# Regrouped products and finer waits in an attention block, and a subtraction moved to GpSimd in a feed-forward

## The edit

In `ffn`, the fifth operation of the rounding of the input and of the hidden values goes from VectorE to GpSimd. Buffers for the shifted values come in twos, and the input of turn `b + 1` is rounded before the hidden values of turn `b`, with its turn and its evacuation half a turn earlier. The token sums, which GpSimd made in four large pieces, are made in 16, one at the end of each turn.

In `attention1`, `max_rows` and `ones_rows` have 128 partitions, and the maximum product reads 64 rows per head (62 of them zero) where it read two. The four `weigh` products and the `sums` stand together ahead of score round 1. ScalarE's evacuations of both go ahead of exp 1, the compacting DMA ahead of the row DMAs, the division by the sums behind the last `low`. The maxima wait for `qk_high`, not `qk_low`.

```diff
-            step = Steps(g, pool)
-            for n in range(4):
-                tiles = slice(n * NT // 4, (n + 1) * NT // 4)
-                lanes_of(step, g, XN[:, tiles], L16, L8, L4)
-                pairs_of(step, g, L4, L2, sums[:, tiles])
+            def unshift_x(b):
+                x_turned.wait(g, b - 1)
+                x_shifted.wait(g, b)
+                g.tensor_tensor(blocks(Xq[:]), blocks(bigx[:]), over(ccx[:], 32), ALU.subtract).then_inc(x_rounded.sem, 1)
+            unshift_x(0)
+            def turn(b, first, last):
+                if not last:
+                    unshift_x(b + 1)
+                for s in range(2):
+                    i = b * 2 + s
+                    h_turned.wait(g, i - 2)
+                    h_shifted.wait(g, i)
+                    g.tensor_tensor(pair(Hq, s), blocks(big[s][:]), over(cc[s][:], 32), ALU.subtract).then_inc(h_rounded.sem, 1)
+                step = Steps(g, pool, b, 12)
+                lanes_of(step, g, XN[:, bass.ds(b * TB, TB), :], L16, L8, L4)
+                pairs_of(step, g, L4, L2, sums[:, bass.ds(b * TB, TB)])
...
             def turn(b, first, last):
                 step = Steps(v, dve, b, PER)
                 step.base = step.base + WSTEPS + XSTEPS
+                if not last:
+                    round_x(step, b + 1)
                 for s in range(2):
                     i = b * 2 + s
                     gelued.wait(v, i)
-                    h_turned.wait(v, i - 2)
-                    pair = lambda ap: blocks(ap[:, 2 * s:2 * s + 2].rearrange("p t h -> p (t h)"))
-                    round_blocks(step, v, pair(H), pair(Hq), blocks(big[:]), am[:], cc[:])
-                    v.sem_inc(h_rounded.sem, 1)
-                    if s == 0 and not last:
-                        round_x(step, b + 1)
+                    h_rounded.wait(v, i - 2)
+                    round_blocks(step, v, pair(H, s), None, blocks(big[s][:]), am[:], cc[s][:])
+                    v.sem_inc(h_shifted.sem, 1)
...
-        MQ = [sb(f"max_rows{i}", [64, TOK], F32R) for i in range(2)]
-        onesr = sb("ones_rows", [64, P], F32R)
+        MQ = [sb(f"max_rows{i}", [P, TOK], F32R) for i in range(2)]
+        onesr = sb("ones_rows", [P, P], F32R)
...
                     for cc in range(2):
-                        rows = slice(32 * cc, 32 * cc + 2)
+                        rows = slice(DH * cc, DH * cc + DH)
                         mm = pe.matmul(pST[:, cc, at:at + w], onesr[rows, :], MQ[s.q % 2][rows, queries], start=False, stop=(at, kb) == rounds[-1])
...
                         if s.max and m == 0:
-                            qk_low.wait(pe, 2 * (r + 2) + 1)
+                            qk_high.wait(pe, 2 * (r + 2) + 1)
...
                         o_in.wait(pe, r - 2)
-                        weigh(before, (0, 1))
+                        weigh(before, range(TB))
+                    if s.sums:
+                        v_in.wait(pe, 2 * s.g + 1)
+                        sums(s.g - 1, 2 * ((q // 2 - 1) % 2))
                     score_round(s, 1)
...
-                    if not s.start:
-                        weigh(before, (2, 3))
-                    if s.sums:
-                        v_in.wait(pe, 2 * s.g + 1)
-                        sums(s.g - 1, 2 * ((q // 2 - 1) % 2))
```

More of the change, by code:

```diff
@@ L319, in round_blocks @@
     step.then(v.tensor_tensor(big, src, over(cc, 32), ALU.add))
-    step.then(v.tensor_tensor(dst, big, over(cc, 32), ALU.subtract))
+    if dst is not None:
+        step.then(v.tensor_tensor(dst, big, over(cc, 32), ALU.subtract))
 def bias_parts(step, v, row, rest, parts):
@@ L352, in ffn @@
         bias = sb("ffn_bias", [P, HID + P], BF16)
-        big = sb("ffn_big", [P, 2 * HID])
+        big = [sb(f"ffn_big{i}", [P, 2 * HID]) for i in range(2)]
+        bigx = sb("ffn_big_x", [P, TOK])
         am = sb("ffn_amax", [P, 32])
-        cc = sb("ffn_magic", [P, 32])
+        cc = [sb(f"ffn_magic{i}", [P, 32]) for i in range(2)]
+        ccx = sb("ffn_magic_x", [P, 16])
         Xq = sb("ffn_xq", [P, TOK], BF16)
@@ L361, in ffn @@
         NT = NB * TB
-        L16, L8, L4, L2 = (sb(f"ffn_lanes{n}", [P, NT // 4, n]) for n in (16, 8, 4, 2))
+        L16, L8, L4, L2 = (sb(f"ffn_lanes{n}", [P, TB, n]) for n in (16, 8, 4, 2))
         sums = sb("ffn_token_sums", [P, NT])
@@ L373, in ffn @@
         x_rounded, x_turned, xT_in, y_out = (Tally(sem("ffn_" + n)) for n in ("x_rounded", "x_turned", "xT_in", "y_out"))
+        x_shifted, h_shifted = Tally(sem("ffn_x_shifted")), Tally(sem("ffn_h_shifted"))
         up, gelued, h_rounded, h_turned, hT_in, down = (
@@ L377, in ffn @@
         block = c.enter_context(nc.Block())
-        WSTEPS, XSTEPS, HSTEPS = 15, 5, 5
+        WSTEPS, XSTEPS, HSTEPS = 15, 4, 4
         PER = XSTEPS + 2 * HSTEPS
         blocks = lambda ap: ap.rearrange("p (n e) -> p n e", e=32)
+        pair = lambda ap, s: blocks(ap[:, 2 * s:2 * s + 2].rearrange("p t h -> p (t h)"))
         @block.sync
@@ L396, in _ @@
             g.memset(ones[:], 1.0).then_inc(zeroed, 1)
-            step = Steps(g, pool)
-            for n in range(4):
-                tiles = slice(n * NT // 4, (n + 1) * NT // 4)
-                lanes_of(step, g, XN[:, tiles], L16, L8, L4)
-                pairs_of(step, g, L4, L2, sums[:, tiles])
+            def unshift_x(b):
[14 more added lines that the diff above has]
+                pairs_of(step, g, L4, L2, sums[:, bass.ds(b * TB, TB)])
+                assert step.n == 12
+            turns(g, NB, turn)
             g.sem_inc(summed, 1)
@@ L410, in _ @@
             round_blocks(step, v, blocks(Wf[:].rearrange("p c k -> p (c k)")), blocks(wq[:, 0]),
-                         blocks(big[:, 0:HID]), am[:, 0:16], cc[:, 0:16])
-            round_blocks(step, v, blocks(Wp[:]), blocks(wq[:, 1]), blocks(big[:, 0:HID]), am[:, 0:16], cc[:, 0:16])
+                         blocks(bigx[:]), am[:, 0:16], ccx[:])
+            round_blocks(step, v, blocks(Wp[:]), blocks(wq[:, 1]), blocks(bigx[:]), am[:, 0:16], ccx[:])
             assert step.n == WSTEPS
@@ L418, in round_x @@
             def round_x(step, b):
-                x_turned.wait(v, b - 1)
+                x_rounded.wait(v, b - 1)
                 xn = XN[:, bass.ds(b * TB, TB), :].rearrange("p t (n e) -> p (t n) e", e=32)
-                round_blocks(step, v, xn, blocks(Xq[:]), blocks(big[:, 0:HID]), am[:, 0:16], cc[:, 0:16])
-                v.sem_inc(x_rounded.sem, 1)
+                round_blocks(step, v, xn, None, blocks(bigx[:]), am[:, 0:16], ccx[:])
+                v.sem_inc(x_shifted.sem, 1)
             round_x(step, 0)
@@ L471, in turn @@
                     i = b * 2 + s
-                    if s == 1 and not last:
-                        x_evac(b + 1)
                     if not (last and s == 1):
@@ L477, in turn @@
                         h_evac(i - 1, 1 - s)
+                    if s == 0 and not last:
+                        x_evac(b + 1)
                     if s == 1 and not first:
@@ L538, in turn @@
                     i = b * 2 + s
-                    if s == 1 and not last:
-                        turn_x(b + 1)
                     if not (last and s == 1):
                         layer1(i + 1, b + s, 1 - s)
+                    if s == 0 and not last:
+                        turn_x(b + 1)
                     if not (first and s == 0):
@@ L1296, in m_rows @@
                         at = (2 * h + k) * TB
-                        sp.dma_start(MQ[i][32 * h + k:32 * h + k + 1, :].bitcast(F32), mT[at:at + TB, :].bitcast(F32)).then_inc(m_put, 16)
+                        sp.dma_start(MQ[i][DH * h + k:DH * h + k + 1, :].bitcast(F32), mT[at:at + TB, :].bitcast(F32)).then_inc(m_put, 16)
             def sums_compact(g):
@@ L1333, in turn @@
                         store_xT(b + 1)
+                    if s.sums:
+                        sums_compact(s.g - 1)
                     if s.turn_m:
                         m_rows(s.r + 1, (q + 1) % 2)
-                    if s.sums:
-                        sums_compact(s.g - 1)
                     if s.y_done:
@@ L1452, in turn @@
                     exp(s, 0)
-                    exp(s, 1)
-                    if s.turn_m:
-                        m_evac(s.r + 1)
                     if not s.start:
@@ L1459, in turn @@
                         den_evac(s.g - 1)
+                    exp(s, 1)
+                    if s.turn_m:
+                        m_evac(s.r + 1)
                     if s.project:
@@ L1560, in turn @@
                         low(s.r + 3, i3, 0)
-                    if s.over:
-                        o_over_sums(s.g - 2, s.at)
                     if s.max:
@@ L1567, in turn @@
                         low(s.r + 3, i3, 1)
+                    if s.over:
+                        o_over_sums(s.g - 2, s.at)
                     if s.out:
@@ L1596, in score_round @@
                 i, rounds = s.q % 4, ROUNDS[k]
+                if k == 0:
+                    qk_low.wait(pe, 2 * s.r + 1)
```

## What the kernel has to compute

```python
def block_quant(v, m_bits, bk):                 # feed-forward of layer 0, m_bits=3, bk=32
    vb = v.reshape(*lead, K // bk, bk)
    amax = jnp.max(jnp.abs(vb), axis=-1, keepdims=True)
    e = jnp.floor(jnp.log2(jnp.maximum(amax, tiny)))
    scale = jnp.exp2(e - m_bits)
    return (jnp.round(vb / scale) * scale).reshape(v.shape)
...
h = lowprec_linear(x, w_fc, b_fc, M_BITS_FC, BLOCK_K)        # 128 -> 512
h = gelu(h)
return lowprec_linear(h, w_proj, b_proj, M_BITS_PROJ, BLOCK_K)
...
def _L1_attn_ref(x, w_q, w_k, w_v, w_o):        # 16 heads of 64
    q, k, v = (jnp.einsum('ntc,hdc->nhtd', x, w) for w in (w_q, w_k, w_v))
    a = jnp.einsum('nhtd,nhsd->nhts', q, k) / jnp.sqrt(dk)
    a = jax.nn.softmax(jnp.where(mask, -jnp.inf, a), axis=-1)    # causal
    y = jnp.einsum('nhts,nhsd->nthd', a, v).reshape(n, t, -1)
    return y @ w_o
```

## Where the time went without the edit

| what | before |
|---|---|
| median of 3 runs (lowest to highest) | 3672.0 us (3670.2 to 3674.66) |
| profiled execution: own time, span | 3674.29 us, 3672.6 us |
| busy in the span: PE, DVE, ACT, POOL | 2950.8, 2355.0, 1521.8, 1172.3 us |
| PE busy, 300 to 400 us (`ffn`) | 48.77 of 100 us, granted clock 0.76 |
| DVE busy, 300 to 400 us (`ffn`) | 85.75 of 100 us |
| PE busy, 2000 to 2900 us (`attention1`) | 874.30 of 900 us, granted clock 1.00 |
| one `ffn` turn, from one reduction of the input (300.84) to the next (313.12) | 12.28 us |
| first score product of an even, an odd and the next even step | 2406.11, 2417.80, 2429.23 us |

### Profiler output for the unedited kernel

How to read it: one execution, slowest core, us unless ns; L and a number is a source line. 1 busy time by engine, 2 the same in 40 slices (tenths; PEclk the granted TensorE clock), 3 DMA queues, 4 the chain that set the end, 5 groups by cost and what they waited for, 6 DMA issues and landing times. The chain is left out here.

```text
span 3672.6 us, 66493 instructions
## 1 busy us (share of the span) xinstructions
PE 2950.8 (80%) x21299; PEld 1958.1 (53%) x21313; DVE 2355.0 (64%) x5884; ACT 1521.8 (41%) x2623; POOL 1172.3 (32%) x1336
## 2 busy tenths in 40 slices
PE   0034367777777776899999999999999996999999
PEld 0023234444444443565565565565665665888888
DVE  8978757777777775455565555555555654555555
ACT  3433334444444444344444444444444442322232
POOL 4530312121212121245555455554554551000000
PEclk9987679999999998799999999999999998999999
DMA  1000112221222131001111011110110102101010
GB/s 46 0 6 0 20 26 49 39 48 34 43 40 45 37 47 39 14 26 33 33 33 33 27 33 33 33 30 28 32 33 33 33 28 61 35 23 34 23 34 23
DMA packets 152526, 116.23 MB, mean 32 GB/s; under 512 B 35506, under 2 KB 127155, under 8 KB 152372
## 3 DMA queue, kind: packets, MB, share of 16 engines
q1 hardware_dynamic: 152372, 114.25, 13.3%
HBM read 60.96 MB, written 17.32 MB: 21 GB/s over the span
## 5 line engine op out<-in xcount | busy, mean ns | idle before, releaser
L1498 DVE CUSTOM_DVE_ANT_0 a_scored<-a_pMax,a_causal 128x128 bf16<-128x128 f32 (+3 forms) x1024 | 451.4, 488 | 390.9 <-PE a_pMax L1620 388.0
L1415 ACT ACTIVATE a_PT<-a_pST 128x1024 f32<-128x1024 f32 (+1 forms) x384 | 338.5, 882 | 617.2 <-PE a_pST L1610 613.9
L846 ACT ACTIVATE a_PT<-a_pST 128x512 f32<-128x512 f32 x640 | 370.6, 597 | 405.2 <-PE a_pST L583 273.4
L907 DVE TENSOR_REDUCE a_max<-a_pMax 128x2 f32<-128x256 f32 (+3 forms) x512 | 406.8, 822 | 196.1 <-PE a_pMax L1043 187.5
L1364 POOL TENSOR_SCALAR_AFFINE_SELECT a_PT<-a_PT 128x256 f32<-128x256 f32 x512 | 242.6, 486 | 749.4 <-ACT a_PT L1415 734.1
L1041 PE MATMUL a_pMax<-a_KS,a_QS 96*128 96x128 bf16 (+3 forms) x1024 | 282.3, 327 | 191.9 <-DMA a_QS<-a_mT 123.1
L1628 PE MATMUL a_pO<-a_PT,a_V 128*64 128x512 f32 (+3 forms) x2048 | 340.1, 454 | 0.5 <-POOL a_PT L1364 0.5
L1901 ACT ACTIVATE m_silu<-m_pG 128x512 f32<-128x512 f32 x256 | 153.3, 599 | 408.6 <-PE m_pG L1993 408.6
L1054 PE MATMUL a_pST<-a_QS,a_KS 99*128 99x512 bf16 (+3 forms) x1024 | 255.9, 315 | 16.4 <-ACT a_PT L846 14.4
L1041 PEld LDWEIGHTS a_pMax<-a_KS,a_QS 96*128 96x128 bf16 x1024 | 106.7, 105 | 296.9 <-issue 186.7
L2001 PEld LDWEIGHTS m_pY<-m_w,m_hT 128*128 128x128 f32 x2048 | 248.0, 191 | 9.9
(11 more groups left out here) (281 smaller groups left out, 6811.8 us busy)
## 6 DMA issues: line engine op xcount, KB each, us to landing
a_rden<-inverse_sums_dram SPq DMA_DIRECT2D x256, 128.0 KB, 2.9
a_QS<-a_parts SPq DMA_DIRECT2D x192, 64.0 KB
a_KS<-a_parts SPq DMA_DIRECT2D x192, 64.0 KB
a_xn_staged<-xn SPq DMA_DIRECT2D x32, 256.0 KB, 2.4
a_max_rows<-a_mT SPq DMA_DIRECT2D x512, 2.0 KB
ln_x<-in_L_attn_x SPq DMA_DIRECT2D x8, 512.0 KB, 7.2
a_x<-in_L_attn_x SPq DMA_DIRECT2D x16, 256.0 KB, 2.9
x_dram<-a_att SPq DMA_DIRECT2D x16, 256.0 KB, 3.3
```

The lines of the kernel that those rows point to most:

```text
L846: a.activation(PT[p][:, k], pST[(5 * p + k) % 2][:], ACT.Exp, scale=SCALE).then_inc(exped.sem, 1)
L907: v.tensor_reduce(MX[:, 2 * p:2 * p + 2, j], pMax[j % 2][:, :, 0:(j + 1) * P], AX.X, ALU.max, negate=True).then_inc(maxed.sem, 1)
L1415: a.activation(PT[s.q % 2][:, :, k * TOK:k * TOK + w], pST[:, :, 0:w], ACT.Exp, scale=SCALE).then_inc(exped.sem, 1)
L1498: last = v.tensor_tensor_reduce(scored[:, cc, at:at + w], pMax[:, cc, at:at + w], causal[:, TOK - w:], -1.0, 3e38, ALU.add, ALU.min, MX[pa ...
```

## A guess before measuring

The prediction took TensorE to bound attention1 and VectorE the feed-forward's turn. From 3672 us it took 124 us for attention1 and 16 us for the feed-forward, giving 3532 us, range 3475 to 3585.

## Timing with the edit

Change in run time: -3.5%.

The changed kernel takes 3542.98 us (median of 4 runs, 3538.77 to 3550.11) where the kernel before takes 3671.1 us. The ratio is 0.9647, with a 95% interval of 0.9635 to 0.9659.

What follows compares the result with a forecast made beforehand.

Steps and rivals of the forecast that it cites:

- 1.5 us for an even step: attention1, even steps: predicted to save about 1.5 us each, waiting on VectorE included.
- The gaps are those of a change of tile shape: attention1, TensorE: excess spacing around the two-row maximum product (0.21, 0.31, 0.32 us against 0.12) read as tile-shape change.
- 0.38 us less in each of three rounds: attention1, TensorE: with 64 rows throughout, last score product to projection should shrink from 0.84 to about 0.46 us.
- Joining the value products ... about 0.25 us: attention1, TensorE: joining the value products removes two more changes of shape, about 0.25 us of a step.
- I expect odd steps to shorten by about 0.6 us: attention1, odd steps: row copies queue behind the inverted sums' copies; that chain is not shortened, limiting the saving.
- The 10 us set aside for late row copies in even steps: attention1: some 10 us deducted from the loop's 134 us for row copies arriving late in even steps.
- about 124 us: attention1 loop: 2.1 us per pair of steps, times 64, about 134 us, less some 10 us.
- A turn saves about 1 us, 16 us in all: Feed-forward: VectorE's 12.28 us turn loses about 3.2 us of subtractions; GpSimd, receiving them, needs about 11 us.
- the 2.3 to 2.8 assumed: Feed-forward, GpSimd: assumed us for each of two large subtractions moved from VectorE, estimated from the 1024-wide row.

## Review

### Why the prediction was right, and where it was not

**The main cause.** The kernel went from 3671 to 3543 us because TensorE's products in `attention1` follow each other more closely: an even step fell from 12.06 to 10.57 us, and 127 us lie in this loop. These 1.49 us have three parts. 0.81 us are the rows: the changed kernel with two rows again takes 11.38 us. 0.34 us are the joined value products, as much as an odd step with two rows gained. The rest, 0.34 us, is the wait for VectorE's `k_low` ahead of the next maxima, which is gone with the wait for `qk_high` in its place (read from the starts; this wait was not changed alone): the maxima started 0.78 us behind the two-row product, and start 0.43 us behind it with the new waits and two rows. The prediction's 1.5 us for an even step was thus right in sum, with the rows smaller and the other two parts larger than it had them.

Two runs take the parts singly, both with the changed feed-forward: with only the 64-row maximum product changed in `attention1` the kernel took 3589 us, with the regrouped products and earlier waits but two rows 3578 us. Together they give 128 us, less than 82 + 94, because odd steps then stop at the row copies: with these issued earlier the kernel took 3475 us.

**The gaps are those of a change of tile shape: right.** The prediction read the 0.2 to 0.3 us around the two-row maximum product as a step between shapes. With 64 rows the score product and the maximum product lie 0.12 us apart; with 32 rows, 0.21 us again, as with two. The Trainium skill, "TensorEngine Tiling (Array Packing)", section "Key Properties", says that changing the tiling mode drains TensorE. The traces agree for these row counts: some 0.1 us at the start of the new shape and as much behind it.

**"0.38 us less in each of three rounds": mis-sized.** The prediction read this from round 2 of the kernel before and took it for all three rounds, 1.14 us a step. Between a kernel with two rows (3578 us) and one with 64 (3475 us, row copies issued early), neither of them waiting for row copies, rounds 0, 1 and 2 gained 0.40, 0.29 and 0.14 us, a whole step 0.81 us. Why round 1 gave less than 0.38 stays open; it gave as little with the 64 rows alone. In round 2 it was another engine: the product behind the maximum product, which makes the scores for the next maxima (`a_pMax`), must wait until VectorE has read out those of round 1. In the trace after, on VectorE and TensorE:

```profile
2304.37 0.69 DVE L1518 CUSTOM_DVE_ANT_0 a_scored<-a_pMax,a_causal 128x512 bf16<-128x512 f32 x1
2304.98 0.08 DVE L1518 DVE_READ_ACCUMULATOR2_ANT a_max<- 128x1 f32 x1
...
2305.12 0.39 PE L1642 MATMUL a_pMax<-a_k_high,a_q_high 64*128 64x256 f32 x2
```

VectorE ends at 2305.06 us and the product starts at 2305.12. The table of waits shows this on the weight load (24.4 us, 125 times), not on the product, so it is easily missed. With only the 64 rows changed in `attention1`, where TensorE came to it later, the round gained the full 0.39 us.

**"Joining the value products ... about 0.25 us": a little small.** With two rows and everything else changed an odd step took 10.75 instead of 11.09 us, 0.34 us less. By the starts, the value products themselves take 0.15 us less (2.30 instead of 1.65 + 0.80), and the turn of the maxima that stood ahead of their second group 0.18 us less. TensorE before, then after:

```profile
2423.47 0.28 PE L1642 MATMUL a_pM<-ident,a_mparts 128*16 128x128 f32 x1
2423.68 0.87 PE L1628 MATMUL a_pO<-a_PT,a_V 128*64 128x256 f32 x8
...
2313.06 0.28 PE L1664 MATMUL a_pM<-ident,a_mparts 128*16 128x128 f32 x1
2313.09 0.48 PE L1610 MATMUL a_pM<-a_xT_high,a_wqT_high 128*128 128x512 f32 x1
```

**"I expect odd steps to shorten by about 0.6 us": wrong in size.** They went from 11.09 to 11.02 us. The prediction held the four row copies of the maxima, which stand in SyncE's queue behind the loads of the inverted sums, for the limit, and took their chain as unchanged in length. The limit was right: with the copies issued ahead of those loads odd steps took 9.94 us and the kernel 3475 us. The step that failed is the unchanged length; the change makes this chain longer. The division by the sums now stands on VectorE right ahead of the odd step's maxima, and it runs beside GpSimd's sums. In the trace before, VectorE and SyncE:

```profile
2415.64 1.22 DVE L1519 TENSOR_TENSOR a_o<-a_o,a_rden 128x1024 f32<-128x1024 f32 x1
2420.23 0.29 DVE L1498 CUSTOM_DVE_ANT_0 a_scored<-a_pMax,a_causal 128x128 bf16<-128x128 f32 x1 [0.89 <-PE a_pMax L1620]
...
2421.88 0.32 SPq L1307 DMA_DIRECT2D inverse_sums_dram<-a_den_compact  x1
```

In the trace after, VectorE, GpSimd, then SyncE:

```profile
2307.98 2.34 DVE L1539 TENSOR_TENSOR a_o<-a_o,a_rden 128x1024 f32<-128x1024 f32 x1
2310.24 0.28 DVE L1518 CUSTOM_DVE_ANT_0 a_scored<-a_pMax,a_causal 128x128 bf16<-128x128 f32 x1
...
2307.95 1.29 POOL L1406 TENSOR_TENSOR a_SM<-a_SM,a_PT 128x512 f32<-128x512 f32 x1
2309.32 1.59 POOL L1407 TENSOR_TENSOR a_SM<-a_SM,a_PT 128x256 f32<-128x256 f32 x1
...
2311.89 0.33 SPq L1327 DMA_DIRECT2D inverse_sums_dram<-a_den_compact  x1
```

The division took 1.22 us before and takes 2.34 here; the maxima start 1.45 us behind their product (2308.79), where it was 0.76 (2419.47), and the store of the inverted sums comes 3.10 us behind that product, where it was 2.41. This ate what the prediction had counted on. In the middle of the loop (medians of 40 odd steps) the fourth copy is issued 9.01 us behind that product, where it was 8.33, and the maximum product that waits for the copies starts 1.67 us later. With the same 1.67 us the chain before ended at 10.00 us, by estimate, 0.66 us ahead of its maximum product at 10.66, close to the prediction's 0.6 us. The chain grew by 0.68 us. That this comes from the new place of the division is read from the traces; the division was not moved back alone. With only the 64 rows changed in `attention1`, where the division kept its old place with the rest of the old order, it took 1.22 us, and the store came 2.41 us behind the product.

**What made up for it.** The sum left out what is special in the two steps of each sequence around the turn of the next input. Before, TensorE waited there for `k_low`, which stood behind the division on VectorE:

```profile
PE a_pM L1584 <- DVE a_k_low L1490: 23.9, 15, 1.6
```

In the changed kernel, with `k_low` ahead of the division, this wait is 5.4 us in all; the even one of these steps fell from 13.96 to 11.58 us and the odd one from 12.54 to 11.77. Beyond the 1.5 and 0.6 us that were counted, that is about 1 us a sequence, 17 us in all. The 10 us set aside for late row copies in even steps did not occur. So "about 124 us" in the loop met 127 partly by luck: the odd steps fell some 25 us short (0.07 instead of 0.6 us in 48 of them), and the 17 us left out and the 10 us deducted for nothing made up for it.

**"A turn saves about 1 us, 16 us in all" in the feed-forward: wrong.** The prediction added up GpSimd's work of a turn to 11 us and took that for the turn. The turn went from 12.28 to 12.47 us on average; only 2 to 3 us were gained, and not in the turns that repeat. The work itself came out as priced, some 11.1 us: the two large subtractions take 1.91 us each, less than the 2.3 to 2.8 assumed, the input's 1.44 on average, and the token sums 5.85 (twelve dependent operations with a wait of about 0.17 us between them, 313.85 to 319.70 us), where the 11 us left them some 4.5. What the sum left out is the time around that work. In the two turns from 299.80 to 324.73 us GpSimd stood still for 2.57 us besides: 0.46 us behind the sums in each, and 1.65 us once, waiting for VectorE, one of whose small operations had stretched from 0.18 to 1.93 us beside GpSimd's own subtraction. That is 1.3 us a turn, as much as the saving that the sum had left. Without the token sums every turn was 9.81 us and the kernel took 3505 us, so it is these sums in GpSimd's stream that take the gain back.

### What to carry to other kernels

A small product of another tile shape between larger ones costs TensorE its own gap and that of its successor; filled up with zero rows to its neighbours' shape it can cost less. When the engine at the bound gets faster, look along each chain that must still arrive in the shorter step, and at the order of the queue that carries it: here four small copies behind four loads cost 68 us, and exchanging them gave half as much again as the change itself. Work moved to an idle engine is priced by that engine's whole stream in the turn: the waits between its small operations and around them, and what its work does to the operations of the engine it was taken from. And where a mean says that nothing changed, look at single turns: here 12.47 us was 9.8 and 15.1 in turn.

### What the runs showed of the hardware that was not expected

Small VectorE operations stretch beside GpSimd. In the feed-forward after, from the timelines of both:

```profile
321.19 1.93 DVE L317 TENSOR_SCALAR ffn_amax<-ffn_amax 128x32 int32<-128x32 int32 x1
...
321.17 1.91 POOL L417 TENSOR_TENSOR ffn_hq<-ffn_big,ffn_magic 128x1024 bf16<-128x1024 f32 x1
```

An operation of 0.18 us elsewhere took 1.93 us and ended 0.04 us behind GpSimd's subtraction. The division by the sums in `attention1` behaves alike: 2.34 us, where it took 1.22 before. GpSimd's addition that had started 0.03 us ahead of it ended at 2309.24 us, and the division 1.08 us behind that, a little less than it takes alone. GpSimd's next addition then took 1.59 us, where it took 0.74 on average before, and ended 0.59 us behind the division.

The Trainium skill, "SBUF — State Buffer", section "SBUF: two separate sides", describes a port pair that VectorE and GpSimd share, as a lock that one instruction holds to its end while the other waits. The rows agree with that: each of the three ends behind the end of the operation that it met, by its own usual length or less.
